# A graph layer with a routed expert network: indirect transfers of 128 rows instead of 125

### What is the reference?

```python
# x (3125, 256); 53,125 edges sorted by dst; 8 experts of 256 -> 1024 -> 256, top 2
h = x + segment_sum((layernorm(x) @ w_gnn)[src] * edge_weight[:, None], dst) + b_gnn
y = layernorm(h)
top_w, top_i = top_k(y @ Wg + bg, 2)
top_w = softmax(top_w)
out = h + sum_e w_dense[:, e] * (gelu(y @ W1[e] + b1[e]) @ W2[e] + b2[e])
```

### What was edited?

The tiles that the sends and the kept gathers touch on the chip get 128 partitions instead of 125, and the transfers cover all of them. The three more rows of each send go to spare rows at the end of y_d, each to one of its own; the three more of each kept gather read row 0 of r_d and are not used. Two index ramps and one memset of yr are added to GpSimd's setup. All other instructions still work on 125 partitions.

```diff
+    REST = 128 - P
+    SPARE = (X * ROOM + 1) * T
-    y_d = nc.dram_tensor("y_d", ((X * ROOM + 1) * T, WIDE), f32, kind="Internal").ap()
+    y_d = nc.dram_tensor("y_d", (SPARE + REST * 2 * NB, WIDE), f32, kind="Internal").ap()
...
-        yr = sb("yr", [P, 2, CM, WIDE])
+        yr = sb("yr", [128, 2, CM, WIDE])
...
-        pos_i = sb("pos_i", [P, 2, NB], i32)
-        kept_i = sb("kept_i", [P, 2, BLOCKS], i32)
+        pos_i = sb("pos_i", [128, 2, NB], i32)
+        kept_i = sb("kept_i", [128, 2, BLOCKS], i32)
...
         def kept_at(b, j):
             if b < SECOND:
-                return G[0:P, 2 * b + j, :]
-            return acc_places[0:P, BLOCKS - SECOND + 2 * (b - SECOND) + j, :]
+                return G[:, 2 * b + j, :]
+            return acc_places[:, BLOCKS - SECOND + 2 * (b - SECOND) + j, :]
...
+            ramp(flat(pos_i[:, :, :]), [[1, 2 * NB]], base=SPARE - P * 2 * NB, step=2 * NB)
+            ramp(flat(kept_i[:, :, :]), [[0, 2 * BLOCKS]])
+            own(pool.memset(yr[:, :, :, :], 0.0))
             own(pool.memset(fill[:, :, :], 0.0))
...
# the readers and writers of yr, pos_i, kept_i and kept_at take [0:P], as
-                chosen(spilt if still else slotpos, pos_i[:, :, c.a:c.z])
+                chosen(spilt if still else slotpos, pos_i[0:P, :, c.a:c.z])
```

More of the change, by code:

```diff
@@ L806, in normalise @@
                 for b in range(c.a, c.z):
-                    nc.scalar.activation(yr[:, c.index % 2, b - c.a, 0:D], xr[:, c.index % 2, b - c.a, :], ACT.Identity,
+                    nc.scalar.activation(yr[0:P, c.index % 2, b - c.a, 0:D], xr[:, c.index % 2, b - c.a, :], ACT.Identity,
                                          bias=nmr[:, b:b + 1], scale=rstd[:, b:b + 1]).then_inc(ch.y, 1)
@@ L997, in turn @@
                     last = nc.tensor.transpose(place[:, m * 128:m * 128 + P],
-                                               yr[:, c.index % 2, b - c.a, m * 128:(m + 1) * 128], ident[0:P, 0:P])
+                                               yr[0:P, c.index % 2, b - c.a, m * 128:(m + 1) * 128], ident[0:P, 0:P])
                 last.then_inc(ch.yt, 1)
@@ L1345, in place_rows @@
                 still = s.index < STILL
-                rows = yr[:, c.index % 2, 0:B, :]
+                rows = yr[0:P, c.index % 2, 0:B, :]
                 def bx(a):
@@ L1386, in place_rows @@
                                                in1=slotpos[:, 0:B, :], op0=ALU.mult, op1=ALU.add))
-                    chosen(slotpos, kept_i[:, :, c.a:c.z])
+                    chosen(slotpos, kept_i[0:P, :, c.a:c.z])
                     for j, sign in enumerate((-0.5, 0.5)):
@@ L1542, in combine @@
                         place = sums_at(b, b + 1)[:, 0, :]
-                        V.scalar_tensor_tensor(out=place, in0=kept_at(b, j), scalar=wts[:, j, b:b + 1], in1=place,
+                        V.scalar_tensor_tensor(out=place, in0=kept_at(b, j)[0:P, :], scalar=wts[:, j, b:b + 1], in1=place,
                                                op0=ALU.mult, op1=ALU.add).then_inc(s_combined[s.index], 1)
```

### What did one profiled run look like?

How to read it: one execution, slowest core, us unless ns; L and a number is a source line. 1 busy time by engine, 2 the same in 40 slices (tenths; PEclk the granted TensorE clock), 3 DMA queues, 4 the chain that set the end, 5 groups by cost and what they waited for, 6 DMA issues and landing times. The chain is left out here.

```text
span 868.5 us, 15446 instructions
## 1 busy us (share of the span) xinstructions
PE 711.3 (82%) x5265; PEld 697.9 (80%) x5265; DVE 487.2 (56%) x1331; ACT 346.4 (40%) x629; POOL 605.7 (70%) x605
## 2 busy tenths in 40 slices
PE   0067579877199899896699999999999987699992
PEld 0067578776199899896699999999999987699992
DVE  6514212344334568675335787963557788657772
ACT  4302000101034436343224555562556663358771
POOL 6377777777777777787777778777778886143343
PEclk9999999998589999997799999999999999889997
DMA  8897774697478867786678789886776994856762
GB/s 227 258 362 206 192 210 142 177 274 210 113 217 256 251 206 233 232 227 198 157 234 260 251 272 267 271 261 199 231 261 186 260 261 132 263 147 166 207 152 38
DMA packets 120960, 188.17 MB, mean 217 GB/s; under 512 B 20450, under 2 KB 93021, under 8 KB 120752
## 3 DMA queue, kind: packets, MB, share of 16 engines
q0 software_dynamic: 34208, 68.88, 29.0%
q1 hardware_dynamic: 54796, 67.31, 26.6%
q10 hardware_dynamic: 31876, 50.97, 18.8%
HBM read 134.16 MB, written 52.85 MB: 215 GB/s over the span
## 5 line engine op out<-in xcount | busy, mean ns | idle before, releaser
L671 POOL DMA_INDIRECT G<-xn_d,src_t x416 | 431.8, 1038 | 141.4 <-issue 111.2
L923 PE MATMUL ps_agg<-S,G 128*128 128x48 f32 x1664 | 251.1, 316 | 60.9 <-DMA G<-xn_d,src_t 60.0
L923 PEld LDWEIGHTS ps_agg<-S,G 128*128 128x128 f32 x1664 | 248.3, 236 | 65.1 <-issue 61.2
L842 ACT ACTIVATE hf<-ps_h,b_t 128x256 f32<-128x256 f32 x264 | 110.6, 470 | 227.5 <-PE ps_h L1051 215.0
L1051 PE MATMUL ps_h<-y_hi,w_hi 128*128 128x256 f32 x528 | 152.1, 288 | 2.6 <-DVE y_lo L1495 1.6
L1051 PE MATMUL ps_h<-y_hi,w_lo 128*128 128x256 f32 x528 | 149.0, 282 | 0.0
L1051 PE MATMUL ps_h<-y_lo,w_hi 128*128 128x256 f32 x528 | 148.4, 281 | 0.0
L1501 DVE TENSOR_TENSOR h_lo<-hf,h_hi 128x512 fp32r<-128x512 f32 x132 | 90.5, 692 | 85.1 <-ACT h_hi L845 83.5
L1247 DVE TENSOR_TENSOR S<-iota_w,rel_t 128x192 f32<-128x192 f32 x104 | 36.8, 359 | 179.2 <-PE ps_agg L923 171.9
L1279 DVE TENSOR_TENSOR w_lo<-w_raw,w_hi 128x1024 fp32r<-128x1024 f32 x104 | 124.6, 1222 | 0.5 <-ACT w_hi L800 0.4
L800 ACT ACTIVATE w_hi<-w_raw 128x1024 fp32r<-128x1024 f32 x104 | 101.9, 1047 | 49.5 <-PE ps_agg L923 49.5
(11 more groups left out here) (197 smaller groups left out, 609.8 us busy)
## 6 DMA issues: line engine op xcount, KB each, us to landing
w_raw<-in_L_ffn_W ACTq DMA_DIRECT2D x48, 1024.0 KB, 6.8
y_d<-fill SPq DMA_DIRECT2D x30, 388.5 KB, 6.0
yg<-y_d SPq DMA_DIRECT2D x35, 259.0 KB, 6.0
y_d<-fill SPq DMA_DIRECT2D x32, 259.0 KB, 9.6
G<-xn_d,src_t POOLq DMA_INDIRECT x416, 4.1
y_d<-fill SPq DMA_DIRECT2D x48, 129.5 KB, 5.3
w_raw<-in_L_ffn_W SPq DMA_DIRECT2D x4, 1024.0 KB, 12.0
r_d<-ost SPq DMA_DIRECT2D x12, 256.0 KB, 6.3
```

The source lines that it names most:

```text
L671: pool.indirect_dma_start(G[:, k, :], None, xn_d, bass.IndirectOffsetOnAxis(src_t[:, n, c:c + 1], 0)).then_inc(main.gathered[n % NR], 16)
L842: nc.scalar.activation(hf[:, j % 2, m, :], ps_h[:, j % 2, m * T:(m + 1) * T], ACT.Gelu, bias=b1_t[:, e * KH + c:e * KH + c + 1]).then_inc( ...
L923: return nc.tensor.matmul(ps_agg[:, k // GT % 2, m * WIN:(m + 1) * WIN], G[:, k, m * 128:(m + 1) * 128], S[:, k, :], start=start, stop=stop)
```

### How fast was the old version?

| what | us |
|---|---|
| median of 3 runs (lowest, highest) | 873.82 (873.75, 877.44) |
| span of the profiled execution | 868.5 |
| TensorE busy | 711.3 |
| GpSimd busy | 605.7 |
| VectorE busy | 487.2 |
| ScalarE busy | 346.4 |

### What was predicted before the run?

The prediction took GpSimd's serial indirect transfers to count only where TensorE or the final chain waits on them. Savings of 5 + 3 + 1 = 9 us took 873.8 to 865 us, between 857 and 871.

### Did it help?

The kernel now needs 1.1% less time.

The changed kernel takes 863.94 us (median of 7 runs, 860.27 to 866.36) against 873.75 us (7 runs, 866.82 to 877.44) for the kernel before on the same chip. The ratio is 0.9894, with a 95% interval of 0.9866 to 0.9922: about 9.3 us faster. Measured once more beside other kernels it was 864.01 us, with a ratio of 0.9897 (0.9854 to 0.9941); one slow execution of the kernel before (891.49 us) is left out of the ratios of that comparison.

The account below looks back on a forecast made before the run.

Parts of the forecast that it names:

- The price of a transfer: GpSimd's issue of 50 sends and 38 kept gathers: 0.24 us less each at 128 rows, 21 us of GpSimd time.
- Five microseconds from the first 26 sends: TensorE's waits for first tiles behind 14 and 12 sends: up to 6 us off, counted as 5.
- GpSimd is not held up in between: During the first 26 sends GpSimd never stalls, so up to 26 x 0.24 = 6 us should come off TensorE's waits.
- From 446 to 720 us TensorE is busy, and what GpSimd saves there is worth nothing: Between 446 and 720 us TensorE is busy nearly all the time, so GpSimd's savings there count nothing.
- Three and one microseconds at the end: At the end: 3 us from the third set's 12 kept gathers, perhaps 1 us from the last set's rows arriving earlier.
- The setup off the path: Before the gathers: new memset and index ramps add about 2.3 us to GpSimd, off the path unless VectorE is held up.
- The feared way to a slower kernel: 0.24 us belong to transfer kind; early memset delays VectorE's normalisation 2 us, gathers start later: 876 us; slower given 0.05.

### Why was the prediction right in its sum, and where its steps missed?

The change makes 88 indirect transfers of 125 rows into transfers of 128 rows. It was forecast at 865 us from 873.8 us, between 857 and 871 us, and took 863.9 us (ratio 0.9894).

**The main cause is GpSimd's own time per transfer.** GpSimd issues its 526 indirect transfers one behind the other, nearly without a break from 33 us until the last sweep begins. With 128 rows a send takes 0.97 us of it instead of 1.18 us, and a kept gather 0.95 us instead of 1.20 us, some 20 us in all. Those at the right places let TensorE's tiles start sooner. What shows it: when a short pause on GpSimd put back about 60% of that time, with the 128-row transfers and their packets as they are, the kernel took 870.5 us, and 1.4 us of the 9.3 us of gain were left, at most 3.7 us by the interval. In that kernel the load of each set's first tile still followed the last send as quickly as in the changed one (1.70 and 1.65 us, against 2.76 and 3.03 us before), so the sooner landing does not carry the gain by itself. Which waits took the time back is open: the trace of that kernel has it between the second set's first tile and the last sweep (300.0 against 296.5 us), 2.8 us of it as longer busy time of TensorE at a slightly lower granted clock (0.98 against 0.99).

**The price of a transfer, forecast as 0.24 us less, was right in size** (0.21 us for a send, 0.26 us for a kept gather). That the count of rows and not their length makes it was right as well; it was read from two gathers with the same row size. It isn't "fewer than 128", though: in a kernel with nine row counts, 126 rows took 1.01 us, 125 took 1.21 us, and 127 took 2.56 us.

**Five microseconds from the first 26 sends: right in the stretch, but by another way.** From the first send to the first tile of the second set, three kernels with 125-row early sends took 228.0, 227.2 and 228.5 us, and five with 128 rows 221.0, 222.5, 221.9, 225.3 and 224.4 us: 4.9 us less in the mean. With the pauses it was 224.7 us. But the forecast's "GpSimd is not held up in between" was wrong. After the first eight sends GpSimd stood waiting for VectorE to place the next rows, 3.3 us in the mean instead of 2.4 us, and about half of what they had saved was lost. In its place came a term that the forecast had left out, the earlier landing of each set's last send: the first tile's load was issued 1.85 us after the last send's instruction had ended, instead of 2.76 us, and in the second set 1.62 us instead of 3.03 us.

**"From 446 to 720 us TensorE is busy, and what GpSimd saves there is worth nothing": not borne out, though no run settles it.** With 128 rows in the 24 late sends alone the kernel was faster, ratio 0.9965 (0.9937 to 0.9992), about 3 us, where the forecast gave them 1 us, for the last set's rows; the interval goes from 0.7 to 5.5 us. The changed kernel itself spends as long as the kernel before between the second set's first tile and the last sweep (296.3 and 296.2 against 296.5 us), so by these traces shorter late sends do no more there than keep the lead that was won before. With the early sends alone a part of it seems to be lost: they brought 2.9 us (ratio 0.9967, 0.8 to 5.0 us), not the 4.9 us that they gain by 420 us. In that trace the work from there to the last sweep took 303.1 us instead of 296.5 us, with a wait of 2.9 us for an edge gather behind slow late sends and a granted clock of 0.85 and 0.93 around it. As that one trace reads, a TensorE without idle time before meant only that it was just behind GpSimd there: once it moves ahead, GpSimd, which has no slack in that stretch, has to move as well.

**Three and one microseconds at the end: right in the stretch, less in the time.** From the first tile of the last sweep to the last add, the kernels with 128-row gathers of the third set's kept results took 133.8 us in the mean (136.1, 133.1, 132.2, 134.0), the others 136.3 us (136.8, 135.5, 135.5, 137.5): 2.5 us, where the 12 gathers were forecast at 3 us. The two groups overlap, and the kernel with the pauses took 133.4 us, although it had half of these gathers' time put back, so this part is not shown to be GpSimd's time. TensorE's two waits for tiles around the start of that sweep went from 8.4 us together to 6.7 and 6.8 us, against 1 us forecast. But with all kept gathers at 128 rows the time from the last add's issue to the end of the span was 9.3 to 10.6 us, and 6.5 to 7.4 us in the other kernels. With the kept gathers alone the kernel measured 0.9978 (0.9950 to 1.0006), not clear of no change. The forecast had no such term. That the sum came out within a microsecond is in part luck. Timed alone, the early sends gave 2.9 us for 5 us forecast, the late sends 3.1 us for 1 us, and the kept gathers 1.9 us for 3 us, each with an interval that reaches its forecast (0.8 to 5.0, 0.7 to 5.5, and none to 4.4 us), and the loss at the end of the span stood against the gains.

**The setup off the path: right.** The new memset took 1.83 us, and the first edge gather was at 32.4 us, before at 33.0 us. The feared way to a slower kernel, 876 us because the price belonged to the kind of transfer and the memset delayed the start, did not happen.

### What carries over to other kernels?

Look at the row count of each indirect transfer, and not only at its bytes: a count with no large divisor up to 16 can cost more time on the issuing engine than padding rows would (127 rows 2.56 us, 125 rows 1.21 us, 120, 126 or 128 rows about 1 us), and spare rows in the destination make the padding harmless. Where one engine issues all of them in series, price a saving by the wait that it ends, take off what is lost at the next wait of that engine, and don't write off a stretch where the consumer has no idle time if the producer has none either; here that last point rests on one trace and a gain of about 3 us with a wide interval.

### What did the runs show of the hardware that was not expected?

- The cost of an indirect gather on GpSimd is not monotonic in its rows: 2.56 us at 127, 1.29 at 124, 1.21 at 125, 1.01 at 126, 0.99 at 120, 0.91 to 0.95 us at 64, 96, 112 and 128. The Trainium skill, "Perfetto Trace Analysis", section "DMA Instruction — SWDGE (GPSIMD)", says that what the profile shows of such an instruction ends when its descriptors are written, and not when the data have moved. The trace agrees: the instruction's 0.97 us stand beside a shortest landing of 2.5 us.
- A 125-row transfer left 80 packets more in the trace than a 128-row one (34,208 against 27,168 for 88 transfers), and its shortest landing was 3.7 us against 2.5 us.
- The execution goes on for some time after the last transfer's data. In the second trace of the changed kernel no bytes move from 855 us on, and the span ends at 862.6 us; in the kernel before none move from 865 us on, and it ends at 868.5 us. The time from the last add's issue to the end was 10.6, 10.6, 10.5 and 9.3 us in the four runs with all 38 kept gathers at 128 rows, and 6.5, 6.6, 6.9, 7.0 and 7.4 us in the five others. What makes it longer wasn't tried and stays open; in these traces it takes back 3 to 4 us of the change.
